# One down pass over four blocks, closed block by block, in place of two split passes in the last chunk

## The diff under test

For the last chunk the split passes and the preloading into wg and wu are taken out, and one second pass over all four blocks takes their place, as in the other chunks. In its last pair of groups the order of the matmuls is turned: all 4 matmuls of block 0 come first, then those of block 1, 2 and 3. Each block's residual sum waits only for that block's last matmul, and its normalization follows at once. The stores of blocks 1 and 3 are issued by SyncE, those of blocks 0 and 2 by GpSimd as before.

```diff
-            def down_pass(half, subs, grp, b2=False, pref=None):
+            def down_pass(half, subs, grp, stagger=False):
                 mmd = None
+                close = {}
                 for hc in range(NH):
                     pi = hc // 2
                     par = pi % 2
-                    use_pre = b2 and pi < 8
                     if hc % 2 == 0:
-                        if use_pre:
-                            l_d = b2w[pi]
-                        else:
-                            pace = (b2_wd_par.get(par) or wd_par.get(par)) if b2 \
-                                else wd_par.get(par)
-                            l_d = dma("sync", wd[:, par * 1024:(par + 1) * 1024],
-                                      wd_s[half, pi],
-                                      deps=[pace, cv_wd],
-                                      tag="lwd%d_%d_%d_%d" % (c, half, grp, hc))
-                        if pref is not None and pi < 8:
-                            b2w[pi] = dma("sync", b2slot(pi), wd_s[1, pi],
-                                          deps=[pref], tag="lb2%d_%d" % (c, pi))
+                        l_d = dma("sync", wd[:, par * 1024:(par + 1) * 1024],
+                                  wd_s[half, pi],
+                                  deps=[wd_par.get(par), cv_wd],
+                                  tag="lwd%d_%d_%d_%d" % (c, half, grp, hc))
                     pbase = 2 * half
+                    if stagger and hc == NH - 2:
+                        first = True
+                        for s in subs:
+                            for hc2 in (NH - 2, NH - 1):
+                                for xi, hsrc in ((0, hTh), (1, hTl)):
+                                    dep = []
+                                    if first:
+                                        dep = [l_d, hh_by.get(NH - 2), hlo_by.get(NH - 2),
+                                               hh_by.get(NH - 1), hlo_by.get(NH - 1)]
+                                        first = False
+                                    mmd = p.add("tensor",
+                                                lambda e, hc2=hc2, s=s, par=par, hsrc=hsrc, xi=xi, pbase=pbase: e.matmul(
+                                                    PS[pbase + s // 2][:, (s % 2) * 512:(s % 2 + 1) * 512],
+                                                    hsrc[:, hc2 * CHUNK + s * 128:hc2 * CHUNK + (s + 1) * 128],
+                                                    wd[:, par * 1024 + (hc2 % 2) * 512:par * 1024 + (hc2 % 2) * 512 + 512],
+                                                    start=False,
+                                                    stop=(hc2 == NH - 1 and xi == 1)),
+                                                deps=dep, tag="mmz%d_%d_%d_%d_%d" % (c, grp, hc2, s, xi))
+                            close[s] = mmd
+                        wd_par[par] = mmd
+                        down_by_hc[NH - 1] = mmd
+                        break
                     first = True
                     for s in subs:
                         for xi, hsrc in ((0, hTh), (1, hTl)):
...
                     if hc % 2 == 1:
-                        if b2:
-                            if not use_pre:
-                                b2_wd_par[par] = mmd
-                        else:
-                            wd_par[par] = mmd
+                        wd_par[par] = mmd
...
-                return mmd
+                return mmd, close
...
-            def ln_tail(s):
+            def ln_tail(s, st_eng="gpsimd"):
...
-                o_st = dma("gpsimd", out_h[:, ci:ci + 1, :],
+                o_st = dma(st_eng, out_h[:, ci:ci + 1, :],
...
-            mA = down_pass(0, allsubs, 0)
+            mA, _ = down_pass(0, allsubs, 0)
             down_evac(0, allsubs, mA)
             if c == NCH - 1:
-                mB1 = down_pass(1, [0, 1], 0, pref=hh_by.get(NH - 1))
-                down_evac(1, [0, 1], mB1)
-                ln_tail(0)
-                ln_tail(1)
-                mB2 = down_pass(1, [2, 3], 1, b2=True)
-                down_evac(1, [2, 3], mB2)
-                ln_tail(2)
-                ln_tail(3)
+                mB, close = down_pass(1, allsubs, 0, stagger=True)
+                for s in allsubs:
+                    down_evac(1, [s], close[s])
+                    ln_tail(s, "sync" if s % 2 else "gpsimd")
             else:
-                mB = down_pass(1, allsubs, 0)
+                mB, _ = down_pass(1, allsubs, 0)
                 down_evac(1, allsubs, mB)
                 for s in range(NSUB):
                     ln_tail(s)
```

More of the change, by code:

```diff
@@ L714, in down_pass @@
                                 first = False
-                            wsrc = ((lambda hc=hc, pi=pi: b2slot(pi)[:, (hc % 2) * 512:(hc % 2) * 512 + 512])
-                                    if use_pre else
-                                    (lambda hc=hc, par=par: wd[:, par * 1024 + (hc % 2) * 512:par * 1024 + (hc % 2) * 512 + 512]))
                             mmd = p.add("tensor",
-                                        lambda e, hc=hc, s=s, hsrc=hsrc, xi=xi, pbase=pbase, wsrc=wsrc: e.matmul(
+                                        lambda e, hc=hc, s=s, par=par, hsrc=hsrc, xi=xi, pbase=pbase: e.matmul(
                                             PS[pbase + s // 2][:, (s % 2) * 512:(s % 2 + 1) * 512],
                                             hsrc[:, hc * CHUNK + s * 128:hc * CHUNK + (s + 1) * 128],
-                                            wsrc(),
+                                            wd[:, par * 1024 + (hc % 2) * 512:par * 1024 + (hc % 2) * 512 + 512],
                                             start=(hc == 0 and xi == 0),
```

## The computation

```python
x = _layernorm(x + attn(x))            # (8, 4096, 1024)
gate = jnp.einsum('bsd,hd->bsh', x, wg)
up   = jnp.einsum('bsd,hd->bsh', x, wu)
h    = jax.nn.silu(gate) * up          # (8, 4096, 3072)
y    = jnp.einsum('bsh,dh->bsd', h, wd)
x = _layernorm(x + y)                  # mean, variance, eps 1e-5
```

## Where the time went without the edit

| what | value |
|---|---|
| time before, median of 3 runs | 2487.84 us (2486.07 to 2752.04) |
| time of the profiled execution | 2485.03 us |
| span of its slowest core (core 6) | 2483.0 us |
| spans of the 8 cores | 2465.1 to 2483.0 us |
| TensorE busy (share of the span) | 2288.0 us (92%) |
| VectorE busy | 538.3 us (22%) |
| ScalarE busy | 382.7 us (15%) |
| GpSimd busy | 256.8 us (10%) |
| L719 (down projection) on the chain that ended last | 24% of the span |
| mean granted TensorE clock | 0.973 to 0.977 of full speed |

### One profiled run, no edit

The page is one execution under the profiler, slowest core; times in us unless marked ns, Lnnn a source line. Parts: engine busy times, 40 slices in busy tenths (PEclk is TensorE's granted clock), DMA queues, the critical chain, the costliest instruction groups (busy, mean ns, idle before and its releaser), DMA issues.

```text
span 2482.8 us, 30712 instructions; the slowest of 8 cores (2465.1 to 2483.0 us)
## 1 busy us (share of the span) xinstructions
PE 2288.0 (92%) x11429; PEld 1080.3 (44%) x11429; DVE 538.3 (22%) x1082; ACT 382.7 (15%) x595; POOL 256.8 (10%) x246
## 2 busy tenths in 40 slices
PE   2662999999999999999999999999999999999996
PEld 1331444444454445444454444444454444434442
DVE  2400123122122123032132122122231221221102
ACT  1100122012110122012210121011220121011100
POOL 0000110011100111011100111011100111001100
PEclk9785999999999999999999999999999999999998
DMA  6896222322133222222123122232213221232223
GB/s 140 121 122 114 68 77 72 98 85 69 51 102 111 68 69 81 89 100 68 63 85 117 62 69 77 77 118 69 77 35 98 83 68 58 64 119 82 77 60 119
DMA packets 64118, 209.94 MB, mean 85 GB/s; under 512 B 7315, under 2 KB 7315, under 8 KB 62372
## 3 DMA queue, kind: packets, MB, share of 16 engines
q1 hardware_dynamic: 57188, 154.17, 19.3%
q0 software_dynamic: 6784, 53.81, 9.8%
HBM read 210.05 MB, written 35.65 MB: 99 GB/s over the span
## 4 chain that ended last, share of the span: by engine, by line
PE 83%; DMA 10%; DVE 2%; another core or an unknown queue 2%; issue 1%; ACT 1%; DVEq 0%; POOL 0%; ACTq 0%; SPq 0%; POOLq 0%
PE pb L617 25%; PE pb L633 25%; PE pb L719 24%; DMA wd<-wd_s 3%; PE pb L301 3%; DMA wu_s<-wuT 2%; DMA wg_s<-wgT 2%; PE pb L464 1%; PE pb L536 1%; PE pb L334 1%; DMA xA<-x 1%; PE pb L268 1%; DVE aoTl L442 1%; DVE htmp L650 0%
## 5 line engine op out<-in xcount | busy, mean ns | idle before, releaser
L633 PE MATMUL pb<-x1Th,wu 128*128 128x512 bf16 x1536 | 583.9, 380 | 66.8 <-DVE htmp L650 66.8
L719 PE MATMUL pb<-wd,hTh 128*128 128x512 bf16 x1504 | 569.9, 379 | 27.3 <-DMA wd<-wd_s 17.1
L617 PE MATMUL pb<-x1Th,wg 128*128 128x512 bf16 x1536 | 584.1, 380 | 6.9 <-ACT sg L643 5.5
L633 PE MATMUL pb<-x1Tl,wu 128*128 128x512 bf16 x1536 | 583.9, 380 | 0.0
L617 PE MATMUL pb<-x1Tl,wg 128*128 128x512 bf16 x1536 | 583.2, 380 | 0.0
L719 PE MATMUL pb<-wd,hTl 128*128 128x512 bf16 x1504 | 569.9, 379 | 0.0
L650 DVE SCALAR_TENSOR_TENSOR htmp<-pb,sg 128x512 f32<-128x512 f32 x192 | 132.8, 692 | 1126.0 <-PE pb L633 990.2
L665 POOL TENSOR_TENSOR hTl<-htmp,hTh 128x512 bf16<-128x512 f32 x192 | 229.4, 1195 | 1130.7 <-ACT hTh L658 1097.7
L633 PEld LDWEIGHTS pb<-x1Th,wu 128*128 128x128 bf16 x1536 | 150.6, 98 | 249.5 <-issue 69.2
L719 PEld LDWEIGHTS pb<-wd,hTh 128*128 128x128 bf16 x1504 | 146.9, 98 | 212.0 <-issue 45.4
L658 ACT CAST hTh<-htmp 128x512 bf16<-128x512 f32 x192 | 118.6, 618 | 749.3 <-DVE htmp L650 749.3
(11 more groups left out here) (131 smaller groups left out, 1123.5 us busy)
## 6 DMA issues: line engine op xcount, KB each, us to landing
wd<-wd_s SPq DMA_DIRECT2D x196, 256.0 KB, 2.6
wg<-wg_s SPq DMA_DIRECT2D x96, 512.0 KB, 3.2
wu<-wu_s SPq DMA_DIRECT2D x96, 512.0 KB, 3.4
out<-x POOLq DMA_DIRECT2D x32, 512.0 KB, 3.0
xA<-x POOLq DMA_DIRECT2D x4, 2048.0 KB, 8.4
xB<-x POOLq DMA_DIRECT2D x4, 2048.0 KB, 8.9
wd_s<-wdT POOLq DMA_DIRECT2D x1, 6144.0 KB, 56.8
wg_s<-wgT POOLq DMA_DIRECT2D x1, 4608.0 KB, 47.3
```

The costliest lines, as they stand in the source:

```text
L617: lambda e, off=off, dc=dc, xsrc=xsrc, rot=rot, xi=xi: e.matmul(PS[rot][:, 0:512], wg[:, off:off + 128], xsrc[:, dc * CHUNK:(dc + 1) * CHUNK],
L633: lambda e, off=off, dc=dc, xsrc=xsrc, rot=rot, xi=xi: e.matmul(PS[rot][:, 512:1024], wu[:, off:off + 128], xsrc[:, dc * CHUNK:(dc + 1) * ...
L719: lambda e, hc=hc, s=s, hsrc=hsrc, xi=xi, pbase=pbase, wsrc=wsrc: e.matmul(PS[pbase + s // 2][:, (s % 2) * 512:(s % 2 + 1) * 512], hsrc[:, ...
```

## Expected

TensorE, starved by reloads, was taken to pace the last chunk's second down pass: 9.7 us saved, mostly given back on VectorE, leaving 1.7 us, plus 0.5 us from the store, 2.2 us in all; forecast 2485.5 us, range 2480 to 2490 us.

## On the chip

The kernel needs nearly the same time, 0.2% less.

| | before | after |
|---|---|---|
| time, median of 22 runs each | 2486.57 us | 2480.67 us |
| ratio to before | | 0.998, 95% interval 0.9972 to 0.9988 |
| profiled execution | 2485.03 us | 2479.14 us |
| span of its slowest core | 2483.0 us (core 6) | 2477.5 us (core 7) |

What follows compares the result with a forecast made beforehand.

Steps and rivals of the forecast that it cites:

- TensorE starves in the split passes: Last chunk's second down pass: a wd pair serves 8 matmuls, about 1.7 us, its reload takes 2.66 us; merging saves 9.7 us.
- half of the time it starves: Last chunk's second down pass: TensorE sets the pace but starves half of the time; 51.1 us where matmuls need 41.4 us.
- Most of it is given back on VectorE: Behind the merged pass: all four blocks' sums and normalizations come at the end, 4 x 4.6 = 18.4 us from near 2455.8.
- 1.3 us for the first square root: VectorE's end chain: first reciprocal waited 1.80 us, the later one 0.52 us; the formerly hidden 1.3 us joins the chain.
- 1.7 us was forecast: End of the last scaling on VectorE: near 2475.4 against 2477.13 before, 1.7 us gained.
- The last store from SyncE saves 0.5 us: Last store: GpSimd's 0.6 us between scaling and transfer mostly falls away, about 0.5 us gained; the 2.89 us transfer stays.
- the sum: End of the kernel: 1.7 us to the last scaling plus about 0.5 us at the last store, 2.2 us in all.
- The way to a slower kernel: Merged pass: reloads stretch beyond 3.45 us or early closes do not start VectorE early; 3 to 5 us return, time 2489 us.

## Afterwards

### Why the prediction was right in direction and short by half

The main cause of the 0.2% is two things of about the same size at the very end of the last chunk. The merged pass that closes block by block gives 1.6 to 2.3 us net, and the last store on SyncE gives 2.5 us, 0.7 us by an earlier landing and 1.8 us because a DRAIN instruction, which takes GpSimd 5.0 us from its last store on, no longer ends last. On the kernel before this DRAIN ended 1.9 us behind the start of the final memset (a small VectorE instruction that waits for all stores) on all 8 cores, and the span 0.2 us behind the DRAIN; after the change it was over 2.0 us ahead of that start. On the slowest cores the time from the first residual sum behind the last chunk's first down pass to the end of the span went from 66.1 to 62.0 us. On one chip, on the mean of cores, it went from 66.9 to 62.1 us, 4.8 us, and the mean span of the cores over the timed executions fell by 5.0 us: within the 0.3 us that such means are uncertain by, nothing is left over ahead of it.

- **TensorE starves in the split passes, one pass over four blocks has no stalls, so the pass is 9.7 us shorter: right.** With the merged pass alone the waits for reloads fell from 8.3 to 0.4 us, and the pass took 42.0 us (2416.78 to 2458.82) where the two split ones took 51.2. With the split kept and its reloads removed by holding all weights, the passes took 41.4 us and the kernel ran 0.45% faster (ratio 0.9955, 0.9937 to 0.9972). Only "half of the time it starves", read as a share of the time, was too much: 9.7 of 51.1 us were lost, a fifth, 8.4 us of them in the first split pass.
- **Most of it is given back on VectorE, 4 x 4.6 us and 1.3 us for the first square root, starting 2.6 us before the pass ends: right.** Forecast 19.7 us, measured 19.8 us (2454.45 to 2474.22). With the merged pass alone, closed for all blocks at once, nothing of the gain was left: ratio 0.9995 (0.9975 to 1.0015), mean span 0.7 us longer than before. With the blocks closed one by one and all stores on GpSimd the mean span was 2.9 us shorter than that: this, and not the merging by itself, makes the pass pay. With the square root's table loaded early, the end was 1.4 us shorter. From the same starting point to the last scaling, the slowest cores went from 60.3 to 58.7 us: 1.6 us, where 1.7 us was forecast.
- **The last store from SyncE saves 0.5 us of GpSimd's issue and the transfer stays: this is the term that was mis-sized.** From the end of the last scaling to the end of the span it was 5.8 us before (2477.13 to 2482.96) and 3.3 us after (2474.22 to 2477.51): 2.5 us. Of it, 0.7 us lies ahead of the final memset: 3.69 us from scaling to memset with GpSimd, 2.96 with SyncE. The forecast 0.5 us of issue came (0.62 us between scaling and transfer became 0.12), and the transfer, held to stay at 2.89 us, took 2.65. The Trainium skill, DMA: Bandwidth & Descriptors, section Specifications, gives a first-byte latency of about 1 us for a transfer from GpSimd and 0.6 us from SyncE; the trace agrees in direction, with 0.7 us between them. The other 1.8 us is GpSimd's DRAIN, which the sum did not have. With the changed kernel's stores put back on GpSimd, the mean span rose by 2.7 us (2475.4 to 2478.1) on the same chip, and the DRAIN ended last again.
- **The way to a slower kernel, that reloads stretch beyond the 3.45 us that a weight pair lasts, or that the early closes do not start VectorE early: neither came.** One reload took 3.49 us, at 2404.56 and so still in the first down pass, and TensorE waited 0.4 us for it; in the merged pass it waited for none. The first sum of the last four began at 2454.45, 0.16 us behind the closing matmuls, which ended at 2454.29.

How the step failed: the prediction followed the chain of waits to its last row, the memset at 2480.82, and held what lies between that row and the end of the span to be unchanged. The span ends at 2483.0. The 2.1 us between the two could be read from the page and the chain before the change; with the last store on SyncE they are 0.3 us.

### What to carry to other kernels

When the last row of the chain of waits ends well ahead of the span, ask what fills the gap; here it was GpSimd's DRAIN, 5.0 us from its last transfer on, and one transfer moved to SyncE took it off the end. Merging two passes to save reloads is worth only what the work behind the pass doesn't give back: the early normalization that the split allowed was worth as much as the waits that it cost, and only closing the merged pass block by block won something, 2.9 us. Holding the weights on the chip for both split passes kept both gains and was nearly twice as good as the change: 9.3 us of mean span against 5.0 us, or a ratio of 0.9955 against 0.9968 to 0.998 in the three comparisons of the change. Its last store still went out from GpSimd, and its span still ended 2.1 us behind the memset (2474.59 against 2472.46), so SyncE should win there too, by an estimate the same 2.5 us; no run tried it.

### What the runs showed that I had not expected

- GpSimd's DRAIN at the end of the program took 4.92 to 5.07 us on every core of all eleven traces, counted from its last store, and the end of all engines waits for it.
- Reload waits do not only cost their mean. The end piece before ran from 62.9 to 66.6 us over cores; with one merged pass from 65.1 to 65.8; with resident weights it was 54.24 to 54.28 us on all eight.
